# Criss-cross attention: values turned to columns inside SBUF, row sums beside the value products

## The diff under test

The DRAM scratch is gone. Each value tile goes into a ring of 16 tiles in SBUF; four transfers per tile copy it to `v_cols`, where a column's 64 pixels lie on 64 partitions, one transfer for one row of the image's even or odd columns, which is one partition of `v_cols`. Row sums are made between value tiles, from the twelfth on. Apply matmuls use 64 of the 128 partitions and 64 output pixels each, 48 to a pair of lines, so the zero blocks and their placing are gone; ScalarE writes the high part of the transposed probabilities in one instruction and VectorE, not GpSimd, the low part. Pixels stand in natural order. Keys lie in one buffer, queries in two. Four query-and-key products of the next image stand among the column sums. The maxima of the input are taken partly beside the next image's products and partly during its similarities, and the softmax steps stand behind value tiles 0 to 8.

```diff
 # queue of transfers (SyncE), per image
-                for t in range(HALF):
-                    sp.wait_ge(v_hi, b * HALF + t + 1)
-                    sp.wait_ge(v_lo, b * HALF + t + 1)
-                    for a in range(2):
-                        sp.dma_start(v_dram[2 * t + a, 0:W, :].rearrange("w (c s) -> w c s", c=CH),
-                                     v_tile(m, t)[64 * a:64 * a + 64]).then_inc(v_stored, 16)
-                sp.wait_ge(v_stored, b * (HALF * 32) + HALF * 32)
...
+                for v in range(TILES):
+                    sp.wait_ge(v_hi, b * TILES + v + 1)
+                    sp.wait_ge(v_lo, b * TILES + v + 1)
+                    for r in range(2):
+                        for k in range(2):
+                            to = 64 * k + first_row(v) + r
+                            sp.dma_start(v_cols[m][to:to + 1].rearrange("p q c n -> p q (c n)"),
+                                         v_tile(v)[64 * r + k:64 * r + 64:2].rearrange("p c n -> p (c n)")
+                                         ).then_inc(v_turned[v % 8], 16)
+                if following:
+                    for i in range(UNITS):
+                        sp.wait_ge(out_mm, b * PAIRS + ROW_PAIRS + 2 * i + 2)
+                        load(b + 1, 1 - m, i)
+                sp.wait_ge(added, b * (2 * PAIRS) + 2 * PAIRS)
+                for c in range(CH):
+                    for q in range(4):
+                        store(b, m, c, q)
 # TensorE
-                            keys = [col_keys(pair, part) for part in (k_high[m], k_low[m])]   # [(HALF, 2), (1, 2), (W, H)]
+                            keys = [ap(part[:, pair:pair + 1], [(HALF, 2), (W, H), (1, 2)])
+                                    for part in (k_high, k_low)]
...
+            def apply(b, m, q):
+                g, k4 = divmod(q, 4)
+                if k4 == 0:
+                    pe.wait_ge(pt_lo, b * SETS + turn_of(g) + 1)
+                if q < ROW_PAIRS:
+                    pe.wait_ge(v_lo, b * TILES + whole_at(q) + 1)
+                    if q >= 2:
+                        pe.wait_ge(added, b * (2 * PAIRS) + 2 * (q - 1))
+                    values_of = [v_tile(whole_at(q) - 2), v_tile(whole_at(q))]
+                else:
+                    i = q - ROW_PAIRS
+                    p = ORDER[i]
+                    if i == 0:
+                        for turned in v_turned:
+                            pe.wait_ge(turned, b * 256 + 256)
+                    pe.wait_ge(added, b * (2 * PAIRS) + 2 * (q - 1 if i < 2 else q - 2))
+                    values_of = [v_cols[m][:, p], v_cols[m][:, ROW_PAIRS + p]]
+                for a, v in enumerate(values_of):
+                    for c in range(CH):
+                        first = 64 * (2 * c + a) if q < ROW_PAIRS else 256 * a + 64 * c
+                        for p_part, v_part in ((0, 0), (1, 0), (0, 1)):
+                            for k in range(2):
+                                line = slice(64 * k, 64 * k + 64)
+                                probabilities = pt[line, g % PT_RING, p_part, P * k4 + 64 * a:P * k4 + 64 * a + 64]
+                                last = pe.matmul(ps[:, out_bank(q) + k, first:first + 64],
+                                                 v[line, c, P * v_part:P * v_part + P], probabilities,
+                                                 start=(p_part == 0 and v_part == 0), stop=(v_part == 1))
+                last.then_inc(out_mm, 1)
+
+            def image(b, m, following):
+                similarities(b, m)
+                pe.wait_ge(qk_lo, b * UNITS + UNITS)
+                for v in range(TILES):
+                    values(b, v)
+                    for g in sets_at[v]:
+                        transposes(b, g)
+                    for p in pairs_at[v]:
+                        apply(b, m, p)
...
+                for i in range(ROW_PAIRS):
+                    apply(b, m, ROW_PAIRS + i)
+                    if following and i in MORE_QK:
+                        qk_split(b + 1, MORE_QK[i])
+                if following:
+                    for s in range(len(MORE_QK), SPLITS):
+                        qk_split(b + 1, s)
+                    pe.wait_ge(added, b * (2 * PAIRS) + 2 * PAIRS)
 # VectorE, per value tile; the second instruction of softmax(b, 8) gives the column probabilities
+                for v in range(TILES):
+                    dve.wait_ge(v_hi, b * TILES + v + 1)
...
+                    softmax(b, v)
+                    for g in sets_at[v]:
+                        probabilities_low(b, g)
+                    for p in pairs_at[v]:
+                        add(b, m, p)
```

More of the change, by code:

```diff
@@ L48, in criss_cross, with whole_at, turn_of @@
     PIX = H * W
-    assert CQ == 64 and H == W == 64 and C == CH * P and bqk.shape[0] == P
+    assert CQ == 64 and H == W == 64 and C == CH * P and B % 2 == 0 and bqk.shape[0] == P
     UNITS = 8
[L51 to L69, removed]
+    U_PIX = 8 * W
+    SPLITS = 2 * UNITS
+    S_PIX = U_PIX // 2
+    TILES = HALF
+    GROUPS = 8
+    ROW_PAIRS = 16
+    PAIRS = 2 * ROW_PAIRS
+    SETS = 8
+    ORDER = [i // 2 + 8 * (i % 2) for i in range(ROW_PAIRS)]
+    V_RING = 16
+    V_BANKS = 3
+    FIRST_PAIR = 12
+    PT_RING = 4
+    MORE_QK = {9: 0, 11: 1, 13: 2, 15: 3}
+    LOW_AFTER = {10: 1, 13: 3}
+    AHEAD = 4
     POOL_QK = (0, 2, 5, 8, 11, 14)
[L71 to L74, removed]
     STATS = 12
-    PITCH = W + 2
-    v_dram = nc.dram_tensor("v_dram", (H, PITCH, 2 * C), F16, kind="Internal").ap()
+    def whole_at(p):
+        return p + 2 + 2 * (p // 2)
+    pairs_at, sets_at = [[] for _ in range(TILES + 1)], [[] for _ in range(TILES + 1)]
+    for p in range(ROW_PAIRS):
+        pairs_at[min(max(FIRST_PAIR + p, whole_at(p) + 2), TILES)].append(p)
+    for g in range(SETS):
+        if g < 4:
+            at = [v for v in range(TILES + 1) if 4 * g in pairs_at[v]][0]
+            sets_at[at - 2].append(g)
+        else:
+            at = [v for v in range(TILES + 1) if 4 * (g - 4) + 3 in pairs_at[v]][0]
+            sets_at[min(at + 2, TILES)].append(g)
+    turns = [g for sets in sets_at for g in sets]
+    def turn_of(g):
+        return turns.index(g)
     with ExitStack() as ctx:
@@ L85, in sem, with shared @@
             return ctx.enter_context(nc.semaphore(name))
+        def shared(*tensors):
+            made = []
+            for name, shape, dt in tensors[:-1]:
+                with nc.sbuf_tensor(name, shape, dt) as t:
+                    made.append(t)
+            name, shape, dt = tensors[-1]
+            return made + [sb(name, shape, dt)]
         wv_hi = sb("wv_hi", [P, CH, C], F32R)
@@ L120, in criss_cross @@
         r_row = sb("r_row", [P, HALF], F32)
[L123 to L138, removed]
+        more_hi, s_row = shared(("more_hi", [P, 2, CH, S_PIX], F32R), ("s_row", [P, HALF, 64], F32))
+        more_lo, s_col = shared(("more_lo", [P, 2, CH, S_PIX], F32R), ("s_col", [P, HALF, 64], F32))
+        with nc.sbuf_tensor("k_high", [P, PIX], F32R) as k_high, nc.sbuf_tensor("k_low", [P, PIX], F32R) as k_low:
+            pass
+        v_ring = sb("v_ring", [P, V_RING, CH, 2 * P], F16)
         with nc.sbuf_tensor("before_weights", [P, CH * PIX - 2 * CH * C - CH * P], F32), \
@@ L181, in criss_cross @@
         x_loaded = [sem(f"x_loaded{i}") for i in range(UNITS)]
-        stored = [[sem(f"stored{c}{q}") for q in range(4)] for c in range(2)] + \
-            [[sem(f"stored{c}")] * 4 for c in range(2, CH)]
+        stored = [[sem(f"stored{c}{q}") for q in range(4)] for c in range(CH)]
         hi_split = sem("hi_split")
@@ L205, in criss_cross @@
         v_lo = sem("v_lo")
-        v_stored = sem("v_stored")
-        col_loaded = [sem(f"col_loaded{i}") for i in range(RING)]
+        v_turned = [sem(f"v_turned{i}") for i in range(8)]
         biased = sem("biased")
         pt_mm = sem("pt_mm")
-        pt_out = sem("pt_out")
         pt_hi = sem("pt_hi")
@@ L243, in by_row, with rows_of @@
[L243 to L259, removed]
+        def rows_of(m, first, n):
+            return xs[m][:, :, first:first + n, :].rearrange("p c h w -> p c (h w)")
@@ new lines, in qk_slot, with v_slot, by_tile, v_tile @@
+        def qk_slot(s):
+            hi, lo = (split_hi, split_lo) if s % 4 < 2 else (more_hi, more_lo)
+            return hi[:, s % 2], lo[:, s % 2]
+        def v_slot(s):
+            return split_hi[:, s % 2], split_lo[:, s % 2]
+        def by_tile(part):
+            return part.rearrange("p c (e n) -> p c e n", e=2)
+        def v_tile(v):
+            return v_ring[:, v % V_RING]
+        def first_row(v):
+            return HALF * (v // 2 % 2) + HALF // 2 * (v % 2) + 2 * (v // 4)
+        def v_bank(v):
+            return ps[:, V_BANK + v % V_BANKS, :].rearrange("p (c n) -> p c n", n=P)
@@ L269, in pt_bank @@
[L269 to L285, removed]
@@ new lines, in criss_cross, with wait_qk_split, wait_v_split @@
+        N_POOL = len(POOL_QK) + SPLITS
+        N_DVE = SPLITS - len(POOL_QK)
```

(294 more changed lines are left out.)

431 lines of the change are left out of this document (108 added, 323 removed).

## The program it belongs to

```
q = Wq x + bq;  k = Wk x + bk;  v = Wv x + bv        # x: 16 images x 512 channels x 64 x 64, q and k: 64 channels
e_h[h,w,g] = q[:,h,w] . k[:,g,w]    (minus infinity where g = h)      # along the column
e_w[h,w,u] = q[:,h,w] . k[:,h,u]                                      # along the row
att = softmax over the 128 similarities of each pixel
out = gamma * (sum_g v[:,g,w] att_h[h,w,g] + sum_u v[:,h,u] att_w[h,w,u]) + x
```

## Baseline

| | us |
|---|---|
| median of 3 runs | 3641.39 (3631.36 to 3643.08) |
| profiled execution | 3636.92, span 3635.1 |
| TensorE busy | 3124.2 (86%) |
| VectorE busy | 2283.0 (63%) |
| ScalarE busy | 1952.8 (54%) |
| GpSimd busy | 1407.7 (39%) |

### Its profile

The page is one execution under the profiler, slowest core; times in us unless marked ns, Lnnn a source line. Parts: engine busy times, 40 slices in busy tenths (PEclk is TensorE's granted clock), DMA queues, the critical chain, the costliest instruction groups (busy, mean ns, idle before and its releaser), DMA issues.

```text
span 3635.1 us, 67569 instructions
## 1 busy us (share of the span) xinstructions
PE 3124.2 (86%) x24064; PEld 2678.0 (74%) x24064; DVE 2283.0 (63%) x2648; ACT 1952.8 (54%) x3347; POOL 1407.7 (39%) x903
## 2 busy tenths in 40 slices
PE   6988989898897988979879798897978979789796
PEld 5777777777777777777767777787777877778776
DVE  5566665766657656576565765657556575565755
ACT  4645556455564555645456454565545645456453
POOL 4434344333344333443334433344333443344432
PEclk9999999999999999999999999999999999999998
DMA  4392653927539275392743927448283482835736
GB/s 142 82 267 88 169 187 86 294 61 183 178 84 290 58 182 177 91 287 62 191 166 91 284 61 209 146 121 256 70 211 132 126 252 70 228 121 134 238 76 203
DMA packets 514379, 577.63 MB, mean 159 GB/s; under 512 B 37344, under 2 KB 431072, under 8 KB 514016
## 3 DMA queue, kind: packets, MB, share of 16 engines
q1 hardware_dynamic: 493536, 539.36, 51.4%
q10 hardware_dynamic: 20480, 33.57, 3.4%
HBM read 270.80 MB, written 268.44 MB: 148 GB/s over the span
## 4 chain that ended last, share of the span: by engine, by line
PE 64%; issue 9%; DMA 9%; DVE 6%; ACT 4%; POOL 4%; ACTq 2%; SPq 1%; DVEq 0%; POOLq 0%
PE ps L413 14%; PE ps L414 14%; PE ps L415 14%; DMA v_ring<-v_dram 8%; PE ps L467 6%; PE ps L468 5%; PE ps L517 4%; PE ps L519 4%; PE ps L518 4%; POOL split_lo L311 3%; DVE xs L756 2%; ACT split_hi L539 2%; ACTq L546 2%; DVE split_lo L311 1%; DVE more_lo L311 1%
## 5 line engine op out<-in xcount | busy, mean ns | idle before, releaser
L311 POOL TENSOR_TENSOR split_lo<-xs,split_hi 128x1024 fp32r<-128x1024 f32 x288 | 743.6, 2584 | 1227.7 <-ACT split_hi L539 958.3
L413 PE MATMUL ps<-wv_hi,split_hi 128*128 128x512 f32 x2048 | 829.2, 405 | 104.4 <-POOL split_lo L311 104.4
L706 DVE SCALAR_TENSOR_TENSOR v_rows<-ps,v_mul,v_rows 128x512 f16<-128x512 f32 x512 | 376.6, 748 | 723.9 <-ACT v_rows L598 721.9
L415 PE MATMUL ps<-wv_hi,split_lo 128*128 128x512 f32 x2048 | 825.9, 403 | 0.0
L414 PE MATMUL ps<-wv_lo,split_hi 128*128 128x512 f32 x2048 | 823.3, 402 | 0.0
L598 ACT ACTIVATE v_rows<-ps,v_mul 128x512 f16<-128x512 f32 x512 | 346.0, 682 | 543.6 <-PE ps L415 542.3
L539 ACT ACTIVATE split_hi<-xs 128x1024 fp32r<-128x1024 f32 x368 | 385.7, 1052 | 387.3 <-PE ps L415 296.0
L413 PEld LDWEIGHTS ps<-wv_hi,split_hi 128*128 128x128 f32 x2048 | 396.1, 193 | 211.9 <-issue 106.2
L517 PE MATMUL ps<-pt,v_ring 128*128 128x128 f16 x2048 | 383.2, 229 | 193.3 <-DMA v_ring<-v_dram 171.3
L766 DVE SCALAR_TENSOR_TENSOR xs<-ps,out_mul,xs 128x512 f32<-128x512 f32 x512 | 369.2, 775 | 256.6 <-PE ps L519 256.1
L414 PEld LDWEIGHTS ps<-wv_lo,split_hi 128*128 128x128 f32 x2048 | 395.6, 193 | 95.6
(11 more groups left out here) (91 smaller groups left out, 6220.8 us busy)
## 6 DMA issues: line engine op xcount, KB each, us to landing
xs<-x_dram SPq DMA_DIRECT2D x256, 512.0 KB, 8.4
v_dram<-v_rows SPq DMA_DIRECT2D x1024, 128.0 KB, 2.4
v_ring<-v_dram SPq DMA_DIRECT2D x512, 256.0 KB, 6.4
out_dram<-xs SPq DMA_DIRECT2D x256, 512.0 KB, 6.5
k_high<-k_high ACTq DMA_DIRECT2D x128, 128.0 KB, 2.6
k_low<-k_low ACTq DMA_DIRECT2D x128, 128.0 KB, 3.0
wv_t_sb<-wv_t_dram SPq DMA_DIRECT2D x1, 1024.0 KB, 6.8
wv_sb<-wv_dram SPq DMA_DIRECT2D x1, 1024.0 KB, 9.5
```

The source lines that it names most:

```text
L311: eng.tensor_tensor(by_row(slot("lo", s)), x_tiles(m, rows_of(s)), by_row(slot("hi", s)).bitcast(F32), ALU.subtract).then_inc(lo_split_poo ...
L413: pe.matmul(dst, lh, rh, start=(c == 0), stop=False)
L415: last = pe.matmul(dst, ll, rh, start=False, stop=(c == CH - 1))
L706: dve.scalar_tensor_tensor(out=v_tile(m, t)[:, :, P:2 * P], in0=v_bank(t), scalar=v_mul[:, 0:1], in1=v_tile(m, t)[:, :, 0:P], op0=ALU.mult ...
```

## Measured

Change in run time: +28.1%.

The kernel after takes 4660.51 us (median of 4 runs, 4633.39 to 4673.7) against 3636.9 in runs beside it: ratio 1.281, 95% interval 1.276 to 1.286. The profiled execution has a span of 4668.1 us. That is 291 us per image instead of 227.

What follows compares the result with a forecast made beforehand. TensorE was taken as busy through most stages, 227.6 us per image; savings of 18 and 4 less costs of 3, 5 and 2 gave -12, so 215.6 per image, 3450 us, range 3200 to 4000.

Steps and rivals of the forecast that it cites:

- this very danger: Value transfers: 128 per image, each putting 64 KB into one single partition, the strongest way to slower; slower had chance 0.40.
- transfers one by one: Value transfers: at 2.4 us each, 307 us per image where about 115 are available, 6400 us or so in all.
- two at a time: Value transfers: if two single-partition transfers run at once, the kernel takes near 3950 us.
- I expect enough of them to overlap: Value transfers: assumed enough single-partition transfers run at once, so the forecast stayed at 3450 us.
- the wait for values read back: Start of column sums: TensorE's wait for values from DRAM, 286 us in all, goes away; 18 us saved per image.
- 4 in the column similarities: Column similarities, 18 us for 67 matmuls: reading key columns in adjacent pairs may save 4 us per image.
- 3 for the matmuls of row and column sums: Sums: 1,536 half-height, half-width matmuls at an assumed 35 ns cost 54 us against about 51; +3 us per image.
- 5 for VectorE: Value stage: row additions and low probabilities join VectorE's work, softmax is packed into nine tiles; +5 us per image.
- 2 for queries and keys: Query-and-key stage, 32 us: four of 16 splits move among the column sums, more maxima beside it; +2 us per image.

## Review

### Why the prediction was wrong

**The main cause.** The change turns values into columns by 128 transfers per image, each of which puts its 32 packets of 2 KB into one single SBUF partition. These go in at 39 to 64 GB/s (stretches of ten microseconds; 50 on average) with all DMA engines occupied, so the 8.4 MB of an image need some 170 us, while the values and row sums beside them need 117. When the same number of transfers with the same packets was made to land in 32 partitions each, the kernel took 3615.27 us instead of 4660.51; a transfer then landed in 2.1 us instead of 17.8, and the stage shrank from 173 to 117 us. So the rest of the change, taken together, does not make the kernel slower than it was (3615.27 against 3633.78 us in runs beside it), though single stages did get longer (below).

**What is narrow.** When only the order of the transfers was changed so that partition p+1 followed p in the queue, instead of p+64, the rate fell to 32 to 39 GB/s and the kernel took 5682.99 us. When the transfers of two tiles were issued together, so that p+16 followed p, it took 4677.82, no better and no worse than p+64 behind p. So p and p+1 share a way in, as far as these runs show, and p does not share it with p+16 or p+64; other distances were not tried. That the order of the sources, changed along with it, costs nothing is argued, not shown. The Trainium skill (SBUF — State Buffer, Door 1: The DMA port swizzle) puts p and p+1 (p even) on one port of about 27 GB/s, and p+16 and p+64 on others; the three orders agree with its grouping, and the rate with neighbours, 32 to 39 GB/s, lies somewhat above one port's figure. The same page of the Trainium skill (Can I just issue two DMAs to hit both halves?) measured only 6% more from two concurrent transfers to the two halves than from one, and says that they serialize. No run here has one transfer alone; but 64 apart beat neighbours by 1020 us, so single-partition transfers to the two halves do not wholly serialize here.

**The step that failed.** The prediction named this very danger, 64 KB into a single partition at a time, priced it at 6400 us for transfers one by one and 3950 us for two at a time, and then set it aside with "I expect enough of them to overlap". There was no row behind that sentence. What the trace of before did hold were 128 KB writes from 64 partitions to DRAM, 2.4 us from issue to landing, which say nothing of 64 KB into one partition. Measured was one transfer every 1.35 us (128 in 173 us), near the 1.2 us of the case with two at a time. That its price came so near is in part luck, since it was taken from another kind of transfer.

**Why the price for it was too low as well.** 3950 us rested on 154 us for the value stage and 93 for the rest of an image. Measured were 173 and 118. The rest alone was underestimated by 25 us, which is 400 us over 16 images; 16 of the 25 are also there when the transfers are spread (109 us). Within the value stage of one image TensorE stood still for up to 17.8 us at a time, its granted clock fell to 0.50, and the matmuls behind a pause followed every 0.43 us instead of 0.23. What these pauses cost beyond the transfers' own time was not measured, since the last transfers end the stage.

**The forecast gain, without the narrow way.** With the transfers spread, 12 us per image were forecast to be saved (18 for the wait for values read back and 4 in the column similarities, less 3 for the matmuls of row and column sums, 5 for VectorE and 2 for queries and keys) and about 1 was. Read from the stages of that run beside those of the kernel before:

- From the first value tile to the first column sum: 117 us instead of 135. This was the mechanism expected, and it paid 18 us. That the forecast took 18 us off for the read-back wait is a coincidence: it added TensorE's wait before matmuls (171.3 us) and before weight loads (114.7 us), but 106 us of these pass at the same time, so the two together cover 180 us, 11 per image. Half-height, half-width matmuls were cheaper than assumed: 48 of them took 0.81 us, 17 ns each, where I had put 35. These 48 serve four lines (two value tiles), not a pair of lines as the description of the change has it. The matmuls of both sums were priced at 3 us more than before; those of the row sums alone cost an estimated 9 us less (16 times 0.81 instead of 24 x 57 ns = 1.37 us). The 5 us for VectorE's added work in the same stage are hardly to be seen there: where its softmax steps fill the chain of waits of that run, from 1240 to 1260 us, TensorE was busy for 17.8 of 20 us.
- Column sums: 36 us instead of 33, though the waits for values read back are gone from them. The granted clock was 0.76 there and 0.92 before; what set the length is open.
- From the last column sum to the first row similarity: 46 us instead of 32. The forecast had +2; measured is +14, and this ate the gain. The chain of waits of that run, behind the last column sum:

```profile
1369.74 0.38 SPq L298
...
1376.57 7.23 DMA out_dram<-xs
1384.43 0.90 issue
1385.32 0.63 POOL q_cols L767
1385.95 2.30 POOL split_lo L285
1388.29 0.39 PE ps L350
```

  The next image's queries lie where this image's result still stands, so its parts must be stored first. GpSimd waits until the eighth of them has landed before it turns the first queries, and the low split that TensorE needs stands behind that in GpSimd's order. From 1368 to 1388 TensorE is busy for 8.4 of 20 us. The granted clock in this stage was 0.79 where it had been 1.00, so part of the +14 may be the clock's. The wait is read from the trace; no run was made that takes it away.
- Column similarities: reading adjacent pairs of keys was to save 4 us. A matmul's mean stayed at 466 ns in the kernel after, the same as before. The gain was zero.

### What to carry to other kernels

Price a transfer by the partitions that it lands in, not by its bytes: here a copy that wrote one partition at a time was slow even with all DMA engines at work on it, and the engines looked fully busy (share 1.04) at 50 GB/s, where they moved 221 in another stage. Where such a copy cannot be avoided, look at the order of the queue, since p+1 right behind p cost 1020 us more here than p+64 or p+16. And where a prediction names a danger whose size no row shows, that case belongs in the middle of the range until something measured says otherwise.

### What the runs showed of the hardware that was not expected

- The order of four transfers, with nothing else changed, was worth 1020 us of 4660.
- With the DMA engines full of single-partition writes, TensorE paused up to 23.3 us at a time without a releaser in the profile, once in the middle of a tile's products, and each such pause over 3 us ended 1.2 to 2.7 us after a 16 KB transfer of an instruction queue landed (65 pauses, 715 us). That it waited for its instructions is read from these times; no run takes the cause away by itself.
- Matmuls that use 64 of the 128 partitions, in turn the lower and the upper half, on 64 columns each, follow one another every 17 ns (48 in 0.81 us at full clock); those of 128x128 weights and 128 columns followed every 57 ns in the kernel before. Four lines thus take 0.81 us instead of 24 x 57 ns = 1.37. The timeline of the run with spread transfers (start us, length us) shows one such set, the next matmul begins 0.81 us after the set does:

```profile
1292.14 0.87 PE L433 MATMUL ps<-pt,v_ring 64*128 64x64 f16 x48
```
